# Cross-attention of a decoder layer: one bias instruction for four units, eight score buffers, queries as pairs of heads

## The chip, the cores and the metric

The kernel runs on one core of a Trainium2 chip. The metric is the device time of one execution in microseconds. Three timed runs of the kernel before gave 881.31, 881.44 and 889.11; the median is 881.44.

## The reference

Two decoder layers over tokens X of 4 x 256 by 256 features. Layer 0: retention with 16 heads of 16, then cross-attention over a memory of 4 x 512 tokens, then a mixture of experts. Layer 1: a time mix, a read of the memory, and a feed-forward part. A normalisation stands after each. The change is in the cross-attention of layer 0 and at its two edges. It flattens the batch: all 1024 queries see all 2048 memory tokens. Queries, keys and values are rounded to 8-bit integers, and so are the probabilities:

```python
s = max(|q|) / 127;  q = round(q / s)            # the same for keys and values
p = softmax(q @ k.T * scale)                     # 16 heads, 1024 x 2048 each
p = round(p / (max(p) / 255)) * (max(p) / 255)   # per row
out = p @ v
```

Here the exponential of a row is computed as exp(s*x - s*max(x) + ln 255) and stored as uint8, so that the largest becomes 255; the sum of the row is taken before the rounding.

## The kernel before, in words

`front` does the retention and prepares keys (`kT`), values (`V`) and queries (`qT`); `attend` does the attention; `mixture` begins the experts. Each is a block of its own: the next begins when all engines are through. Every engine has its own program and they meet at semaphores; the order within an engine is written out by hand.

**Attention.** There are 4 batches (i) of two tiles of 128 queries, and 16 heads: 32 units (u) per batch, 128 in all, and each unit is 128 queries against 2048 keys. For one unit:

- TensorE, `scores` (L1225): two halves of 1024 columns, each of two matmuls of 512 columns, into the two halves of `pS`. The contraction runs over 128 partitions. A head has 16 features, held three times in 64 partitions (keys in three parts, 48 of them used), and two heads share a slice of `kT`; the query slice of a head has zeros in the other head's 64 partitions.
- VectorE, `take` (L1297): copies a half from PSUM to `sc` and takes its largest value along; then `maximum` (L1303) of the two halves and `bias` (L1309), each one step behind, so that they never wait for the instruction just before. `take` of half 0 waits until ScalarE has read the unit four back, since `sc` has R = 4 buffers.
- ScalarE, `exps` (L1376): the exponential of 2048 columns with this bias, to uint8.
- SyncE, `turn` (L1181): a transposing DMA of pairs of bytes, `pr` to `pk`.
- GpSimd, `expand` (L1197): casts the bytes to bf16, `pk` to `pt`.
- TensorE, `values` (L1236): 16 matmuls with 16 columns, LV = 7 units behind the scores, between the two halves of them.
- VectorE, `finish` (L1316, L1317): after 16 units, division by the row sums.

Batch 0 is written out; batches 1 to 3 are a hardware loop (`Fori(1, B)`) on TensorE, VectorE, ScalarE and SyncE. GpSimd has the last batch outside. After the scores, seven units of values are left, and between them TensorE turns and projects the finished batches (`turn`, L1257; `project`, L1267), while VectorE adds them to X, takes statistics and normalises (L1349, L1485, L1511). The last unit but one is cast by ScalarE (L1388), the last by GpSimd.

**Preparation of queries.** For each batch VectorE rounds them and copies them three times into `qst` (L1002), TensorE turns 16 heads of two tiles, 32 transposes of 128 x 128 (L718), into two banks by turns, and ScalarE copies each bank to `qT` (L477), four copies a batch. `qT` [128, 16 heads, 1024] also holds the decay table D of the retention (L852), which is why its first copy waits for the retention's end. X of a batch is turned (L697), copied (L467) and multiplied by the query weights (L704), and VectorE takes the result (L984); batches 2 and 3 do this at the very end, one after the other.

**Start of the experts.** TensorE turns the rows of biases (L1633), ScalarE copies them (L1781), and only then TensorE turns the first tokens (L1647), which ScalarE copies too (L1795).

## Time and profile before

| | |
|---|---|
| median of three runs | 881.44 us |
| the profiled execution | 876.81 us, of which 875.1 are its span |
| PE, matmuls | 692.5 us, 79% |
| DVE | 715.5 us, 82% |
| ACT | 471.5 us, 54% |
| POOL | 325.3 us, 37% |
| granted clock of TensorE, mean | 0.889 |

PE is TensorE, DVE VectorE, ACT ScalarE, POOL GpSimd, SP SyncE. The granted clock is a share of 2.4 GHz; at any moment it is 0.5 or 1. The attention lasts from about 216 us to 556 us, the preparation lies before it, the experts after. The busy share of matmuls counts modelled ends, and a row's bracket says how long the engine had been idle before it and who released it.

### The profile page before, as it was taken

What the parts mean: (1) busy time and instruction counts of PE and PEld (TensorE: products, weight loads), DVE (VectorE), ACT (ScalarE), POOL (GpSimd) and SP (SyncE); (2) the same over time, 40 slices, a digit from 0 to 9 for tenths busy, and PEclk for the clock granted to TensorE, in tenths of its full rate; (3) what the DMA queues carried; (4) which work ended last, traced back from release to release, by engine and by line L of the source; (5) the groups of instructions that cost most, each with busy time, mean ns of one, the idle gap of its engine ahead of it and who ended that gap; (6) DMA issues with size and microseconds to landing.
All of it is one profiled execution on the core that took longest, in us unless ns stands there. A gap on an engine that the chain in (4) does not pass through costs nothing. (4 is left out here: it accounts for less than half of the span.)

```text
span 875.1 us, 15009 instructions
## 1 busy us (share of the span) xinstructions
PE 692.5 (79%) x5049; PEld 423.5 (48%) x5091; DVE 715.5 (82%) x1573; ACT 471.5 (54%) x576; POOL 325.3 (37%) x234
## 2 busy tenths in 40 slices
PE   5999998945767677666666777889999999799764
PEld 4677776644133333323332334656555656577542
DVE  1869678793999999989998999488777688878864
ACT  5143231443788888878887888322323232126653
POOL 4002122240477777767776777300000011222110
PEclk9999897986787978868888678999999999999987
DMA  7200000400455556545555555730000000000000
GB/s 200 89 26 1 1 1 1 120 1 0 78 106 108 104 102 110 104 91 107 107 98 97 103 105 106 208 118 1 0 1 0 1 0 1 1 1 1 1 24 25
DMA packets 153563, 51.42 MB, mean 59 GB/s; under 512 B 137662, under 2 KB 152602, under 8 KB 153498
## 3 DMA queue, kind: packets, MB, share of 16 engines
q1 hardware_dynamic: 152954, 50.11, 27.1%
q8 instruction: 31, 0.51, 0.2%
q10 hardware_dynamic: 544, 0.52, 0.2%
q14 instruction: 34, 0.28, 0.1%
HBM read 16.01 MB, written 1.05 MB: 19 GB/s over the span
## 5 line engine op out<-in xcount | busy, mean ns | idle before, releaser
L1297 DVE TENSOR_SCALAR_CACHE_REDUCE att_sc<-att_pS 128x1024 f32<-128x1024 f32 x256 | 310.1, 1215 | 5.6 <-ACT att_pr L1376 4.7
L1376 ACT ACTIVATE att_pr<-att_sc,att_nb,sq_all 128x2048 uint8<-128x2048 f32 x128 | 268.0, 2094 | 53.3 <-DVE att_nb L1309 53.3
L1197 POOL CAST att_pt<-att_pk 128x2048 bf16<-128x2048 uint8 x127 | 240.6, 1897 | 105.3 <-DMA att_pk<-att_pr 103.7
L1225 PE MATMUL att_pS<-kT,qT 128*128 128x512 bf16 x470 | 185.2, 477 | 100.0 <-DVE att_sc L1297 90.5
L1225 PEld LDWEIGHTS att_pS<-kT,qT 128*128 (+1 forms) x512 | 31.0, 101 | 183.3 <-issue 124.4
L1236 PEld LDWEIGHTS att_pO<-V,att_pt 128*128 128x128 bf16 x2048 | 75.9, 101 | 47.2 <-issue 28.6
L1497 POOL TENSOR_SCALAR rstd<-mv 128x2 f32<-128x2 f32 (+2 forms) x25 | 8.4, 337 | 213.4 <-DVE mv L1489 213.3
L1236 PE MATMUL att_pO<-V,att_pt 128*128 128x16 bf16 x2048 | 73.3, 172 | 2.1 <-POOL att_pt L1197 2.1
L1791 ACT ACTIVATE moe_h<-moe_pU,bcol 128x512 f32<-128x512 f32 x32 | 22.0, 688 | 93.0 <-PE moe_pU L1665 93.0
L1665 PE MATMUL moe_pU<-moe_xT,wup 128*128 128x512 f32 x128 | 60.6, 596 | 0.3 <-ACT moe_xT L1795 0.3
L1690 PE MATMUL moe_pE<-wdn,moe_hh 128*128 128x256 f32 x192 | 47.5, 392 | 3.7 <-DVE moe_xt L1883 3.7
L1690 PEld LDWEIGHTS moe_pE<-wdn,moe_hh 128*128 128x128 f32 x192 | 36.9, 195 | 21.4 <-issue 15.1
L1864 DVE SCALAR_TENSOR_TENSOR moe_az<-moe_pZ,bcol,moe_h 128x512 f32<-128x512 f32 x32 | 24.0, 749 | 27.0 <-ACT moe_tz L1809 26.9
L463 ACT ACTIVATE fr_oF<-fr_pA 128x256 f32<-128x256 f32 x16 | 6.2, 386 | 64.1 <-PE fr_pA L594 64.1
L852 DVE TENSOR_TENSOR fr_ret<-fr_pS,qT 128x768 f32<-128x768 f32 x32 | 30.6, 956 | 8.8 <-PE fr_pS L579 8.2
L369 POOL TENSOR_SCALAR fr_vs<-fr_vs 128x32 f32<-128x32 f32 x4 | 1.2, 310 | 91.8 <-DVE fr_vs L885 91.8
L1673 PE MATMUL moe_pZ<-moe_h,wsw 128*128 128x512 f32 x64 | 33.3, 602 | 0.9 <-DVE moe_az L1864 0.9
L1665 PEld LDWEIGHTS moe_pU<-moe_xT,wup 128*128 128x128 f32 x128 | 23.9, 192 | 20.5 <-issue 18.8
L1883 DVE SCALAR_TENSOR_TENSOR moe_xt<-moe_pE,moe_w,moe_xt 128x256 f32<-128x256 f32 x80 | 33.1, 476 | 0.5
L1809 ACT ACTIVATE moe_tz<-moe_pZ,moe_bswh 128x512 f32<-128x512 f32 x32 | 22.0, 688 | 19.8 <-PE moe_pZ L1673 19.8
L594 PE MATMUL fr_pA<-fr_ret,fr_vext 128*32 128x128 f32 x384 | 28.2, 284 | 1.1 <-DVE fr_ret L852 1.1
L581 PE MATMUL fr_pS<-fr_qs,fr_ks 32*128 32x256 f32 x128 | 23.9, 450 | 3.8 <-DVE fr_vext L843 3.2
(305 smaller groups left out, 1219.2 us busy)
## 6 DMA issues: line engine op xcount, KB each, us to landing
wdn<-in_ctx SPq DMA_DIRECT2D x4, 512.0 KB, 4.3
att_pk<-att_pr SPq DMA_TRANSPOSE x128, 3.1
ffn_wf<-in_L_ffn_w_gating SPq DMA_DIRECT2D x2, 1024.0 KB, 6.0
mem<-in_ctx SPq DMA_DIRECT2D x4, 512.0 KB, 9.3
ffn_wf<-in_L_ffn_w_linear SPq DMA_DIRECT2D x1, 1024.0 KB, 9.5
out<-X SPq DMA_DIRECT2D x4, 256.0 KB, 2.1
X<-in_x SPq DMA_DIRECT2D x1, 768.0 KB, 8.9
wup<-in_L_ffn_Wup SPq DMA_DIRECT2D x2, 384.0 KB
```

What stands on the lines that cost most here:

```text
L594: last = nc.tensor.matmul(pF[o, min(part, 1), :], vext[:, part // 2, h, :], r, start=(part < 2), stop=(part != 1))
L852: nc.vector.tensor_tensor(out=ret[:, p % 2, :, :], in0=pS[:, 2 * (p % 2):2 * (p % 2) + 2, 0:S + P], in1=D[:, h:h + 3:2, :], op=ALU.mult).t ...
L1197: nc.gpsimd.tensor_copy(pt[:, r, :].rearrange("p (j b q) -> p j b q", b=2, q=P), pk[:, r, :, :].bitcast(U8).rearrange("p j (q b) -> p j b ...
L1225: last = nc.tensor.matmul(pS[:, half, n * 512:(n + 1) * 512], qT[:, h, bass.ds((2 * i + c) * P, P)], kT[:, h // 2, k0:k0 + 512], start=Tru ...
L1236: last = nc.tensor.matmul(pO[:, c, h * HD:(h + 1) * HD], pt[:, u % R, k * P:(k + 1) * P], V[:, k, h * HD:(h + 1) * HD], start=(k == 0), st ...
L1297: nc.vector.tensor_scalar(sc[:, r, half * HK:(half + 1) * HK], pS[:, half, :], 1.0, None, ALU.mult, ALU.max, accum_out=mx[:, r, half:half ...
L1376: nc.scalar.activation(pr[:, r, :], sc[:, r, :], ACT.Exp, bias=nb[:, r:r + 1], scale=sq[:, bass.ds(gu, 1)], accum_out=den[:, c, h:h + 1]). ...
L1665: last = nc.tensor.matmul(pU[:, k % 2, :], wup[:, c, n, :], xT[:, it % 2, c, :], start=(c == 0), stop=(c == EC - 1))
L1673: nc.tensor.matmul(pZ[:, :], wsw[:, min(n, N), :], h0[:, k % 3, :], start=True, stop=True).then_inc(s_z, 1)
L1690: last = nc.tensor.matmul(o, hh[:, k % 4, t * P:(t + 1) * P], wdn[:, n, :], start=True, stop=True)
L1864: nc.vector.scalar_tensor_tensor(out=az[:, k % 2, :], in0=pZ[:, :], scalar=bcol[:, BSW + min(n, N):BSW + min(n, N) + 1], in1=h0[:, k % 3, ...
L1883: ins = nc.vector.scalar_tensor_tensor(out=x, in0=o, scalar=w[:, it % 2, t, n:n + 1], in1=x if n else X[:, ch * CT + t, :], op0=ALU.mult, ...
```

## The change

- `sc`, the maxima and the biases get eight buffers (RS); `pr`, `pk` and `pt` keep four. VectorE waits for the exponential eight units back.
- `maximum` and `bias` of each unit are replaced by three instructions for a group of four units: `largest`, `scaled`, `biases`, which are put between the first takes of the next group. The last 24 units of the last batch keep single ones, and its last four are computed right after the unit's second take.
- The values run 11 units behind the scores (LV), and in the last four units of the last batch two units of values follow each unit of scores, so that seven are left again.
- Batches 1 and 2 are written out on TensorE; on VectorE and ScalarE the loop covers batches 1 and 2 only. The last batch is written out on all but SyncE.
- Queries are turned as pairs of heads: `qT` is [128, 8, 1024], and the scores of a head use 64 partitions of it and of `kT`. D is split into halves, one of them a buffer of its own.
- GpSimd casts half of the last unit and ScalarE the other half; the normalisation of the second pair of tiles comes after the last `finish`.
- In `mixture` the first tokens are turned and copied before the biases.

The core of the diff:

```diff
@@ front: memory
-                                        in1=D[:, h:h + 3:2, :], op=ALU.mult).then_inc(s_ret, 1)
+                                        in1=Ds[h // HH][:, h % HH:h % HH + 3:2, :], op=ALU.mult).then_inc(s_ret, 1)
...
             def queries_turned(i):
                 for t in range(2):
-                    for hh in range(2):
-                        act.wait_ge(s_qTp, 4 * i + 2 * t + hh + 1)
-                        nc.scalar.activation(qT[:, hh * (H // 2):(hh + 1) * (H // 2), i * S + t * P:i * S + (t + 1) * P],
-                                             sbank(2 + hh).rearrange("p (h k) -> p h k", h=H // 2), ACT.Copy).then_inc(s_qTs, 1)
+                    act.wait_ge(s_qTp, 2 * i + t + 1)
+                    nc.scalar.activation(qT[:, :, i * S + t * P:i * S + (t + 1) * P],
+                                         sbank(2 + t).rearrange("p (h k) -> p h k", h=H // 2), ACT.Copy).then_inc(s_qTs, 1)
...
+                    for hp in range(H // 2):
+                        last = nc.tensor.transpose(sbank(2 + t)[:, hp * P:(hp + 1) * P],
+                                                   qst[:, t, 2 * hp:2 * hp + 2, :].rearrange("p a e -> p (a e)"), identb[:, :])
+                    last.then_inc(s_qTp, 1)
...
             def stage_queries(i):
...
-                    for a in range(2):
-                        dst = qst[:, t, a::2, 64 * a:64 * a + 3 * HD].rearrange("p h (r e) -> p h r e", r=3)
-                        last = nc.vector.tensor_copy(dst, qi[:, t, a::2, :].unsqueeze(2).broadcast_to([P, H // 2, 3, HD]))
+                    dst = qst[:, t, :, 0:3 * HD].rearrange("p h (r e) -> p h r e", r=3)
+                    last = nc.vector.tensor_copy(dst, qi[:, t, :, :].unsqueeze(2).broadcast_to([P, H, 3, HD]))
@@ attend
-    LV = 7
+    RS, Q = 8, 4
+    GROUPS = U // Q
+    SINGLE, PROMPT = U - 24, U - 4
+    LV = 11
...
+        def half_unit(u, part):
+
+            r, j = u % R, range(KT // 2)[part * KT // 4:(part + 1) * KT // 4]
+            j = slice(j[0], j[-1] + 1)
+            return (pt[:, r, :].rearrange("p (j b q) -> p j b q", b=2, q=P)[:, j],
+                    pk[:, r, :, :].bitcast(U8).rearrange("p j (q b) -> p j b q", b=2)[:, j])
...
+            for u in range(U - 2):
+                expand(B - 1, u)
+            norm.rsqrt(pool, G[0])
+            pool.wait_ge(s_tr[(U - 1) % R], 16 * uses(B - 1, U - 1) + 16)
+            pool.wait_ge(s_pv, U * B - R)
+            nc.gpsimd.tensor_copy(*half_unit(U - 1, 0)).then_inc(s_ex, 1)
+            norm.rsqrt(pool, G[1])
...
-                    last = nc.tensor.matmul(pS[:, half, n * 512:(n + 1) * 512], qT[:, h, bass.ds((2 * i + c) * P, P)],
-                                            kT[:, h // 2, k0:k0 + 512], start=True, stop=True)
+                    rows = slice(64 * (h % 2), 64 * (h % 2 + 1))
+                    last = nc.tensor.matmul(pS[:, half, n * 512:(n + 1) * 512], qT[rows, h // 2, bass.ds((2 * i + c) * P, P)],
+                                            kT[rows, h // 2, k0:k0 + 512], start=True, stop=True)
...
+            def last_batch(i):
+
+                LEFT = 7
+                more = U - (LV - LEFT)
+                for u in range(U):
+                    scores(i, u, 0)
+                    v = u - LV + max(0, u - more)
+                    back(values, i, v + LV, LV, False)
+                    scores(i, u, 1)
+                    if u >= more:
+                        values(i, v + 1)
+
             batch(0, True)
-            with pe.Fori(1, B) as i:
+            for i in range(1, B - 1):
                 batch(i)
+            last_batch(B - 1)
...
+            def largest(i, k):
+                gg, s = group(i, k)
+                dve.wait_ge(s_mx, 2 * Q * gg + 2 * Q)
+                nc.vector.tensor_reduce(out=mq[:, s], in_=mx[:, s, :], axis=AX.X, op=ALU.max).then_inc(s_max, 1)
+
+            def scaled(i, k):
+                gg, s = group(i, k)
+                dve.wait_ge(s_max, gg + 1)
+                nc.vector.tensor_tensor(out=nb[:, s], in0=mq[:, s], in1=nsq[:, bass.ds(Q * gg, Q)], op=ALU.mult).then_inc(s_scl, 1)
+
+            def biases(i, k):
+                gg, s = group(i, k)
+                dve.wait_ge(s_scl, gg + 1)
+                nc.vector.tensor_scalar(nb[:, s], nb[:, s], LN255, None, ALU.add).then_inc(s_nb, 1)
...
+            def batch(i, first=False, single=U, prompt=U):
+
                 for u in range(U):
+                    k, n = u // Q, u % Q
                     take(i, u, 0, first)
-                    back(maximum, i, u, 1, first)
+                    if u <= single + 1:
+                        if n == 0:
+                            before(largest, i, k, first)
+                        if n == 1:
+                            before(biases, i, k, first)
+                    if single < u <= prompt:
+                        maximum(i, u - 1)
                     take(i, u, 1, first)
-                    back(bias, i, u, 1, first)
+                    if u <= single and n == 0:
+                        before(scaled, i, k, first)
+                    if single < u <= prompt:
+                        bias(i, u - 1)
+                    if u >= prompt:
+                        maximum(i, u)
+                        bias(i, u)
...
-            for tiles in G:
-                norm.apply(dve, tiles, tile, tile)
+            norm.apply(dve, G[0], tile, tile)
             finish(B - 1, 1)
+            norm.apply(dve, G[1], tile, tile)
@@ mixture, TensorE
-            pe.wait_ge(s_w, moe["loaded"])
-            nc.tensor.transpose(pG[:, 0:NB], brow[0:NB, :], ident[0:NB, 0:NB]).then_inc(s_bc, 1)
-            pe.wait_ge(s_bcr, 1)
...
+            pe.wait_ge(s_w, moe["loaded"])
             pe.wait_ge(s_half, 1)
             turn_tokens(0)
+            nc.tensor.transpose(pG[:, 0:NB], brow[0:NB, :], ident[0:NB, 0:NB]).then_inc(s_bc, 1)
```

## Rows read from the trace of the kernel before

**Rows 1.** Busy time by engine, then clock, DMA share, GB/s: attention, 216 to 544 us.

```profile
216.00:544.00 328.00, 229.61 (x2446) 101.26 (x2486) 321.55 (x780) 275.55 (x252) 236.30 (x125) 0.80 0.54 101
```

**Rows 2.** Groups of lines by form: out, in, count, busy us, mean ns, idle before.

```profile
L1297 DVE TENSOR_SCALAR_CACHE_REDUCE att_sc<-att_pS 128x1024 f32<-128x1024 f32 x256 | 310.1, 1215 | 5.6 <-ACT att_pr L1376 4.7 <-PE att_pS L1225 0.9
...
L1236 PE MATMUL att_pO<-V,att_pt 128*128 128x16 bf16 x2048 | 73.3, 172 | 2.1 <-POOL att_pt L1197 2.1
...
L1309 DVE TENSOR_SCALAR att_nb<-att_mx,att_nsq 128x1 f32<-128x1 f32 x128 | 26.7, 209 | 0.0
```

**Rows 3.** The tile of scores: durations min, median, max in ns, first and last start.

```profile
L1297 DVE TENSOR_SCALAR_CACHE_REDUCE att_sc<-att_pS x256: 1207/1214/1225, 216.8 to 542.7; 128x1024 f32<-128x1024 f32 x128
```

**Rows 4.** Timeline, start of the attention: start us, duration us, instruction, idle before.

```profile
216.81 1.22 DVE L1297 TENSOR_SCALAR_CACHE_REDUCE att_sc<-att_pS 128x1024 f32<-128x1024 f32 x1 [0.93 <-PE att_pS L1225]
217.97 1.22 DVE L1297 TENSOR_SCALAR_CACHE_REDUCE att_sc<-att_pS 128x1024 f32<-128x1024 f32 x1
218.10 2.18 PE L1225 MATMUL att_pS<-kT,qT 128*128 128x512 bf16 x4 [0.58 <-DVE att_sc L1297]
```

**Rows 5.** Timeline, attention at both clocks, batch 2.

```profile
401.11 0.60 PE L1225 MATMUL att_pS<-kT,qT 128*128 128x512 bf16 x2 [0.75 <-DVE att_sc L1297]
...
406.68 1.23 DVE L1297 TENSOR_SCALAR_CACHE_REDUCE att_sc<-att_pS 128x1024 f32<-128x1024 f32 x1
...
406.80 1.03 PE L1225 MATMUL att_pS<-kT,qT 128*128 128x512 bf16 x2 [0.16 <-DVE att_sc L1297]
...
407.95 1.22 DVE L1297 TENSOR_SCALAR_CACHE_REDUCE att_sc<-att_pS 128x1024 f32<-128x1024 f32 x1
...
408.10 1.01 PE L1225 MATMUL att_pS<-kT,qT 128*128 128x512 bf16 x2
...
409.16 1.21 DVE L1297 TENSOR_SCALAR_CACHE_REDUCE att_sc<-att_pS 128x1024 f32<-128x1024 f32 x1
```

**Rows 6.** Timeline of TensorE in the retention: a*b is rows by columns of the array.

```profile
111.63 0.70 PE L581 MATMUL fr_pS<-fr_qs,fr_ks 32*128 32x256 f32 x4
112.16 0.39 PE L579 MATMUL fr_pS<-fr_qs,fr_ks 32*128 32x128 f32 x4
112.48 0.85 PE L594 MATMUL fr_pA<-fr_ret,fr_vext 128*32 128x128 f32 x12
```

**Rows 7.** Timeline where batches meet: first take of batch 1, then before batch 2.

```profile
296.43 1.22 DVE L1297 TENSOR_SCALAR_CACHE_REDUCE att_sc<-att_pS 128x1024 f32<-128x1024 f32 x1
...
372.63 2.09 ACT L1376 ACTIVATE att_pr<-att_sc,att_nb,sq_all 128x2048 uint8<-128x2048 f32 x1 [0.36 <-DVE att_nb L1309]
...
379.75 1.23 DVE L1297 TENSOR_SCALAR_CACHE_REDUCE att_sc<-att_pS 128x1024 f32<-128x1024 f32 x1 [2.37 <-ACT att_pr L1376]
```

**Rows 8.** Timeline, end of the attention: last bias, last exponential, normalisation, last cast.

```profile
544.20 0.21 DVE L1309 TENSOR_SCALAR att_nb<-att_mx,att_nsq 128x1 f32<-128x1 f32 x1
544.22 2.09 ACT L1376 ACTIVATE att_pr<-att_sc,att_nb,sq_all 128x2048 uint8<-128x2048 f32 x1 [0.28 <-DVE att_nb L1309]
...
546.32 2.08 ACT L1376 ACTIVATE att_pr<-att_sc,att_nb,sq_all 128x2048 uint8<-128x2048 f32 x1
...
552.26 2.95 DVE L1511 TENSOR_SCALAR X<-X,mv,rstd 128x256 f32<-128x256 f32 x4
552.69 2.05 POOL L1197 CAST att_pt<-att_pk 128x2048 bf16<-128x2048 uint8 x1
```

**Rows 9.** Timeline, end of the preparation of queries.

```profile
189.39 0.69 DVE L901 TENSOR_TENSOR fr_y<-fr_pY,fr_xr 128x512 f32<-128x512 f32 x1 [1.20 <-PE fr_pY L630]
...
205.25 0.69 DVE L984 TENSOR_TENSOR fr_qf<-fr_pS,rows 128x512 f32<-128x512 f32 x1 [7.27 <-PE fr_pS L704]
...
213.42 1.94 ACT L477 ACTIVATE qT<-fr_pS 128x1024 bf16<-128x1024 bf16 x2 [0.21 <-PE fr_pS L718]
```

**Rows 10.** Timeline, first instructions of the experts on TensorE.

```profile
556.43 0.21 PE L1633 MATMUL moe_pG<-ident,brow 22*128 22x22 f32 x1 [1.07 <-PEq L1111]
...
556.92 1.81 PE L1647 MATMUL moe_pX<-ident,X 128*128 128x128 f32 x8 [0.28 <-ACT bcol L1781]
```

More of the change, by code:

```diff
@@ L414, in decays @@
                 for h in heads:
-                    last = nc.scalar.activation(D[:, h, 0:S], diff[:, :], ACT.Exp, scale=decay[:, h:h + 1])
+                    last = nc.scalar.activation(Ds[h // HH][:, h % HH, 0:S], diff[:, :], ACT.Exp, scale=decay[:, h:h + 1])
                 return last
@@ L1207, in _ @@
                     expand(i, u)
-            for u in range(U):
-                if u != BY_SCALAR:
-                    expand(B - 1, u)
-                if u == BY_SCALAR:
-                    for tiles in G:
-                        norm.rsqrt(pool, tiles)
+            for u in range(U - 2):
[5 more added lines that the diff above has]
+            norm.rsqrt(pool, G[1])
         @block.tensor
@@ L1291, in take @@
             def take(i, u, half, first=False):
-                gu, r = U * i + u, u % R
+                gu, r = U * i + u, u % RS
                 dve.wait_ge(s_sc, 2 * gu + half + 1)
-                if half == 0 and not (first and u < R):
-                    dve.wait_ge(s_pr, gu - R + 1)
+                if half == 0 and not (first and u < RS):
+                    dve.wait_ge(s_pr, gu - RS + 1)
                 nc.vector.tensor_scalar(sc[:, r, half * HK:(half + 1) * HK], pS[:, half, :], 1.0, None, ALU.mult, ALU.max,
@@ L1298, in take, with group @@
                                         accum_out=mx[:, r, half:half + 1]).then_inc(s_mx, 1)
-            def maximum(i, u, first=False):
-                gu, r = U * i + u, u % R
-                dve.wait_ge(s_mx, 2 * gu + 2)
-                nc.vector.tensor_reduce(out=mx[:, r, 2:3], in_=mx[:, r, 0:2], axis=AX.X, op=ALU.max).then_inc(s_max, 1)
-            def bias(i, u, first=False):
-                gu, r = U * i + u, u % R
-                dve.wait_ge(s_max, gu + 1)
-                nc.vector.tensor_scalar(nb[:, r:r + 1], mx[:, r, 2:3], nsq[:, bass.ds(gu, 1)], LN255,
-                                        ALU.mult, ALU.add).then_inc(s_nb, 1)
+            def group(i, k):
+                return GROUPS * i + k, slice(Q * k % RS, Q * k % RS + Q)
@@ new lines, in maximum, with bias @@
+            def maximum(i, u):
+                r = u % RS
+                dve.wait_ge(s_mx, 2 * (U * i + u) + 2)
+                nc.vector.tensor_reduce(out=mq[:, r:r + 1], in_=mx[:, r, :], axis=AX.X, op=ALU.max).then_inc(s_max1, 1)
+            def bias(i, u):
+                gu, r = U * i + u, u % RS
+                dve.wait_ge(s_max1, u - SINGLE + 1)
+                nc.vector.tensor_scalar(nb[:, r:r + 1], mq[:, r:r + 1], nsq[:, bass.ds(gu, 1)], LN255,
+                                        ALU.mult, ALU.add).then_inc(s_nb1, 1)
@@ L1319, in finish, with before @@
                                         in1=den[:, c, :].unsqueeze(2).broadcast_to([P, H, HD]), op=ALU.mult).then_inc(s_o, 1)
-            def batch(i, first=False):
+            def before(f, i, k, first):
+                if k:
+                    f(i, k - 1)
+                elif not first:
+                    f(i - 1, GROUPS - 1)
+            def batch(i, first=False, single=U, prompt=U):
                 for u in range(U):
+                    k, n = u // Q, u % Q
                     take(i, u, 0, first)
-                    back(maximum, i, u, 1, first)
-                    take(i, u, 1, first)
-                    back(bias, i, u, 1, first)
+                    if u <= single + 1:
[5 more added lines that the diff above has]
+                        maximum(i, u - 1)
+                    take(i, u, 1, first)
+                    if u <= single and n == 0:
[5 more added lines that the diff above has]
+                        bias(i, u)
                     if u == LV + 1 and not first:
@@ L1332, in _ @@
             batch(0, True)
-            with dve.Fori(1, B) as i:
+            with dve.Fori(1, B - 1) as i:
                 chain.enter(i - 1, 2)
                 batch(i)
-                chain.leave(B - 1)
-            maximum(B - 1, U - 1)
-            bias(B - 1, U - 1)
+                chain.leave(B - 2)
+            batch(B - 1, single=SINGLE, prompt=PROMPT)
             def turned(n):
@@ L1358, in _ @@
             added(2)
-            for tiles in G:
-                norm.apply(dve, tiles, tile, tile)
+            norm.apply(dve, G[0], tile, tile)
             finish(B - 1, 1)
+            norm.apply(dve, G[1], tile, tile)
         @block.scalar
@@ L1380, in _ @@
                 exps(0, u, True)
-            with act.Fori(1, B) as i:
+            with act.Fori(1, B - 1) as i:
                 for u in range(U):
                     exps(i, u)
-            u, r = BY_SCALAR, BY_SCALAR % R
+            for u in range(U):
+                exps(B - 1, u, single=SINGLE)
+            u, r = U - 2, (U - 2) % R
             act.wait_ge(s_tr[r], 16 * uses(B - 1, u) + 16)
@@ L1741, in _ @@
             last.then_inc(s_y, 1)
+            pe.wait_ge(s_bcr, 1)
             gates(0)
```

68 lines of the change are left out of this document (37 added, 31 removed).

## The prediction

> **What bounds the kernel now.** I read the page's busy shares first, where no engine is full over the span, then the busy time and granted clock of stretches, then the groups of lines, and then the timeline of the few places that the change touches. In the attention stage one engine is full: of the 328 us from 216 to 544 VectorE is busy for 99%, ScalarE and GpSimd for less, and the mean granted clock of TensorE is 0.80 [rows 1]. The groups of lines say what VectorE does there: 256 copies of 1024 score columns out of PSUM ("takes", L1297), and two tiny instructions for each unit of 2048 columns, a maximum (L1303) and a bias (L1309) [rows 2]. The other engines wait for these in turn.
>
> **The pace of VectorE.** Start to start, a take that is followed by the maximum costs 1.21 us (407.95 to 409.16) and one followed by the bias 1.265 (406.68 to 407.95) [rows 5], so a unit costs 2.475. The whole stage agrees: 127.5 units are 315.6 of the 325.9 us from the first take to the last [rows 3], and two gaps (below) and seven divisions of finished heads fill the rest. The first two takes of the stage have nothing between them: 216.81 to 217.97, 1.16 us [rows 4]. The next interval, also bare, is 1.21, but there the take waits: the matmuls that fill the buffer again start at 218.10 and need 1.03 at the low clock. So the bare take is worth 1.16 and the two tiny instructions cost 0.05 and 0.105, the latter half of its own 209 ns.
>
> **Takes and biases.** For four units the change leaves eight takes with three tiny instructions between them: five bare intervals of 1.16, one with the grouped maximum (1.21, as L1303), two with the scaling and the addition (1.265 and 1.24, nearest to L1309; bounds 1.16, if all hides, and 1.37, a bare take and the whole 209 ns of L1309 [rows 2]). That is 9.52 against 4 x 2.475 = 9.90. It holds for 26 groups, since the last 24 units of the last batch keep one bias each: 26 x 0.385 = **-10.0 us** if only VectorE set the pace.
>
> **TensorE beside it.** At 2.4 GHz a fill of one of the two score banks is two matmuls in 0.60 us (401.11), at 1.2 GHz 1.03 (406.80) [rows 5]. The mean of 0.80 means that 40% of the stage runs at the low level. There fill 0 starts at 406.80, the sums over values come next, fill 1 starts 1.30 later at 408.10, and its take another 1.06 later at 409.16, at the very moment that VectorE is free [rows 5]. With bare takes it is no longer so. A fill starts 1.29 after the take that frees its bank (216.81 to 218.10 [rows 4]), take 1 of the next unit can start 1.30 + 1.06 later, so at 3.65 after take 0, and take 0 repeats after 2.36 at the least. Followed for a few units this alternates between 2.36 and 2.45, on average 2.405, and 2.425 with the tiny ones.
>
> The scores are also computed on 64 partitions instead of 128, and the sums over values that stand between two fills stay on 128, so the array changes its form twice in a unit. The trace of before has such changes in the retention: four L581 and four L579 (both 32*128) and then L594 (128*32) follow each other, with 0.53 and 0.32 us to the next kind [rows 6]. L581 has twice the columns of L579; if going on cost the same with and without a change of form, 128 columns would be worth 0.21 and going on 0.11 each time. So a change costs at least nothing and at most about the whole 0.11; I take 0.05, the middle. Each change is added to the cold path alone: the mean is 2.405 + s for two changes of s each in two units, so 2.475 with the tiny ones. At 2.4 GHz the fills end 0.4 us before VectorE wants them, and nothing is lost. The Trainium skill (TensorEngine Tiling (Array Packing), Key Properties) says that a change of tiling mode, not of the tile alone, drains TensorE. These rows show no more than 0.11; a full drain is a rival below. So 42 of the 104 units lose 0.095 each of what VectorE gains, 4.0 us, and takes and biases bring **-6.0**; in the last 24 units the changes cost 10 cold units 0.03, **+0.3**.
>
> **The gap between batches.** VectorE stands still for 2.37 us between batch 1 and 2 [rows 7] and once more between batch 2 and 3, but not between 0 and 1, where the code is straight (the take at 296.43 has no idle time before it). The trace names ScalarE's exponential as releaser. What the take waits for by the code is the one four units back, and that one began at 372.63 and was over at 374.7, before the idle time began at 377.4. What the two places have in common is the loop's jump. The diff takes the last batch out of the loops of VectorE, ScalarE and GpSimd, so one jump of two goes: **-2.45**. The Trainium skill (Runtime: NRT & Kernel Launch, Instruction fetch mechanics) has a taken branch pay a fetch of its target. By that rule, the trace agrees, with 2.4 us. If the attribution to ScalarE were right, eight buffers would take away both gaps, -4.9. ScalarE now has a jump of its own inside a stretch in which it works in bursts: four exponentials of 2.10 [rows 8] take 8.4 of every 9.52 us, and the score buffer that they free is wanted 3.4 us after the first has ended. That covers a jump of 2.4.
>
> **The end of the stage.** The last four biases are computed at once after their takes, and each then waits for its maximum: after the last take, which ends at 544.0, the bias starts at 544.20 and another 0.1 to 0.2 follow before a take could, 0.3 for a pair, so 4 x 0.15 = **+0.6** over the present 0.155 [rows 8]. The last exponential can start at once instead of behind the one before it; it now ends at 548.4, 4.4 us after the last take, then 2.5 after it, and the last cast, 2.05 us on GpSimd [rows 8], is halved. Little of these 3 us reaches the end. VectorE's own chain runs through the projection of three batches to 552.26, then normalises four tiles (2.95) and finishes the last heads (about 0.7, until about 556.1). The new order is two tiles 1.48, finish 0.7, two tiles 1.48, which ends at 555.9 by the old clock. **-0.2**; bounds 0 and -3.
>
> **The queries' layout.** Transposes and their copies are halved: two copies of 0.97 per batch instead of four (L477) [rows 9]. At the end of the preparation nothing else runs: the last pair starts at 213.42 and ends at 215.36, and it and its start-up go, **-2.15**. For batch 2 thirty-two transposes, the later half of which waits for copies, stand ahead of L697, L467 and L704, for which VectorE waits 7.27 until 205.25; sixteen fewer let L697 start two copies earlier: **-2.0**. For batch 1 the second pair delays the copy of L459, and VectorE waits 1.20 at 189.39, of which half: **-0.6**. Batch 0 hides behind VectorE. Four staging copies become two double ones, which saves their start-up: **-0.1** in all, at most 0.3. Nothing else in front grows: the decay table only lies in two places. Sum -4.9; between -2.2, the last alone, and -6.
>
> **The start of the experts.** The tokens are turned at once instead of after a transpose and a copy of biases (556.43 to 556.92 [rows 10]): **-0.5**, since TensorE then works without a pause to 559.9. The unrolled code of TensorE costs nothing, as batch 0 runs unrolled too; if its fetching stalled, VectorE would wait.
>
> **The sum.** -6.0 + 0.3 - 2.45 + 0.6 - 0.2 - 4.9 - 0.5 = -13.2 us (the parts as rounded above). The profiled execution took 876.81 us, 4.6 less than the median of 881.44, a spread that I take over unchanged: 863.6 for such an execution, **868 us** for the median.
>
> **Rivals.** (a) A bare take isn't 1.16 but 1.21, the first interval being special. Then a group gives 0.17, not 0.385, VectorE brings -4.4 and TensorE is no bound: about 870. For it: only one bare interval is free of a wait; against: each take's reading of its accumulator starts 1.14 to 1.16 after the take. Chance 0.13.
> (b) Nothing at all from takes, because ScalarE or TensorE becomes the bound in the bursts: -7.2, 874. Against it is ScalarE's 2.10 below 2.38. Chance 0.15.
> (c) No price for the change of form, and the clock stays high more often as TensorE has less idle time: -17, 864. Chance 0.15.
> (d) Slower: in form for 64 rows the array drains at each change, by the 172 ns that the shortest matmul lasts [rows 2] and some 30 of restart, and with half the rows idle the granted clock stays at 0.5 all through the stage (the first 10 us of it are at about 0.6 now). Then a unit costs 2.405 + 0.2 + 0.02 = 2.625 for 104 units, +15.6, and 0.17 more for 24, +4.1; with -7.4 of the rest that is +12, 894. It decides from 0.11 us for a change on, at that clock; at the present clock even 0.2 leaves a gain of 5. Chance 0.07. The full drain of the Trainium skill's page is the first half of this rival.
>
> **Chances.** The forecast, 865 to 871, has 0.5. The measurement of this kernel can tell about 1%, 8.8 us, from no change. Faster by more (below 872.6) are the forecast, (c) and (a), 0.78, less 0.05 for their own spread: 0.73. Slower by more needs (d) in full: 0.05. The rest, 0.22. The range of 8 in 10 leaves out (d) and the end beyond (c): 860 to 878.
>
> **What would show it.** Takes with nothing between them 1.16 apart where the pair of matmuls lasts 0.60, and intervals of up to 1.29 before half 1 where it lasts 1.03; attention from the first take to the last in about 318 us; one gap of 2.4, between batch 1 and 2; the first take 4.8 us earlier than now; a mean clock near 0.8; the end of the stage not shorter by more than 1 us. A first-to-last of 325 or waits for TensorE before most takes would prove me wrong.

## The result and the profile after

The kernel after takes **919.35 us** (median of four runs, 909.59 to 930.27) against 881.38 for the kernel before on the same chip. The forecast was 868. In some executions, whatever the edit, the granted clock behind the attention is lower (0.91 to 0.93 instead of 0.95 or 0.96) and that stretch takes 327 to 334 us instead of 317 to 319, so the ratios leave the longest runs out (two of the four of after), and the experiments are compared by their attention as well as by their time. The ratio of after to before is 1.031, with a 95% interval of 1.019 to 1.043. The profiled execution of after took 909.64 us, 32.8 more than the 876.81 of before.

The page of the kernel after, its first lines (busy time, share and instructions of each engine; then TensorE's granted clock in 40 slices of the span):

```profile
span 907.8 us, 14239 instructions
PE 777.3 (86%) x5027; PEld 415.5 (46%) x5027; DVE 747.3 (82%) x1435; ACT 454.9 (50%) x569; POOL 319.7 (35%) x234
PEclk9999997865555555555555555799999999899987
```

The clock is at 0.5 in every slice that lies wholly in the attention. The same stretch as [rows 1]:

```profile
216.00:544.00 328.00, 281.48 (x2139) 82.55 (x2140) 320.18 (x568) 237.56 (x227) 207.10 (x110) 0.50 0.53 90
```

VectorE is still busy for 98% of the time, but TensorE's matmuls, ScalarE's instructions and GpSimd's casts in it are 10 to 13% fewer than in [rows 1]. So VectorE is still the engine that is full, and what the others wait for comes more slowly. The groups of lines say with what (busy us and mean ns of one, then the idle time before them):

```profile
L1325 DVE TENSOR_SCALAR_CACHE_REDUCE att_sc<-att_pS 128x1024 f32<-128x1024 f32 x256 | 305.7, 1218 | 8.7 <-PE att_pS L1239 6.7
L1335 DVE TENSOR_REDUCE att_mq<-att_mx 128x4 f32<-128x8 f32 x26 | 4.1, 156 | 0.0
L1340 DVE TENSOR_TENSOR att_nb<-att_mq,att_nsq 128x4 f32<-128x4 f32 x26 | 29.0, 1116 | 0.0
L1345 DVE TENSOR_SCALAR att_nb<-att_nb 128x4 f32<-128x4 f32 x26 | 21.1, 810 | 0.0
L1355 DVE TENSOR_SCALAR att_nb<-att_mq,att_nsq 128x1 f32<-128x1 f32 x24 | 5.0, 209 | 0.1
```

The takes last as long as in [rows 2]. The grouped maximum (L1335) is as short as was forecast. The scaling (L1340) and the addition (L1345), on four columns, last about a whole microsecond, five to seven times as long as the maximum beside them; the single bias (L1355), on one column, keeps its 209 ns.

By stage, from the profiled executions (us; "attention" is from the first take's start to the last one's, "edge" from there to the experts' first matmul):

| kernel | first take | attention | edge | rest | granted clock 216 to 544 |
|---|---|---|---|---|---|
| before | 216.8 | 325.9 | 13.7 | 318.7 | 0.80 |
| after | 212.4 | 362.8 | 13.3 | 319.3 | 0.50 |

The whole difference of the spans, 32.7, is -4.4 in front, **+36.9 in the attention**, -0.4 at its edge and +0.6 behind. The rest is the same code everywhere.

### The profile page after: what moved, and what is told of

Its sections match the earlier page's. It is cut to its first block and busy times, and to the rows that moved or that the text cites. A ratio compares the mean times of both kernels' runs of the same rounds, so it can differ in the third digit from the quotient of the medians.

```text
span 907.8 us, 14239 instructions
## 1 busy us (share of the span) xinstructions
PE 777.3 (86%) x5027; PEld 415.5 (46%) x5027; DVE 747.3 (82%) x1435; ACT 454.9 (50%) x569; POOL 319.7 (35%) x234
## 5 line engine op out<-in xcount | busy, mean ns | idle before, releaser
L1445 ACT ACTIVATE att_pr<-att_sc,att_nb,sq_all 128x2048 uint8<-128x2048 f32 x128 | 266.5, 2083 | 98.5 <-DVE att_nb L1345 95.5
L1325 DVE TENSOR_SCALAR_CACHE_REDUCE att_sc<-att_pS 128x1024 f32<-128x1024 f32 x256 | 305.7, 1218 | 8.7 <-PE att_pS L1239 6.7
L1239 PE MATMUL att_pS<-kT,qT 64*128 64x512 bf16 x512 | 259.1, 618 | 49.3 <-DVE att_sc L1325 41.7
L1209 POOL CAST att_pt<-att_pk 128x2048 bf16<-128x2048 uint8 x126 | 236.9, 1893 | 143.1 <-DMA att_pk<-att_pr 108.1
L1250 PEld LDWEIGHTS att_pO<-V,att_pt 128*128 128x128 bf16 x2048 | 65.0, 105 | 101.4 <-issue 54.3
L1239 PEld LDWEIGHTS att_pS<-kT,qT 64*128 64x128 bf16 x512 | 32.9, 107 | 170.7 <-DVE att_sc L1325 165.9
L1250 PE MATMUL att_pO<-V,att_pt 128*128 128x16 bf16 x2048 | 75.9, 175 | 0.0
L1340 DVE TENSOR_TENSOR att_nb<-att_mq,att_nsq 128x4 f32<-128x4 f32 x26 | 29.0, 1116 | 0.0
```

The source lines that it names most:

```text
L1209: nc.gpsimd.tensor_copy(pt[:, r, :].rearrange("p (j b q) -> p j b q", b=2, q=P), pk[:, r, :, :].bitcast(U8).rearrange("p j (q b) -> p j b ...
L1239: last = nc.tensor.matmul(pS[:, half, n * 512:(n + 1) * 512], qT[rows, h // 2, bass.ds((2 * i + c) * P, P)], kT[rows, h // 2, k0:k0 + 512] ...
L1250: last = nc.tensor.matmul(pO[:, c, h * HD:(h + 1) * HD], pt[:, u % R, k * P:(k + 1) * P], V[:, k, h * HD:(h + 1) * HD], start=(k == 0), st ...
L1325: nc.vector.tensor_scalar(sc[:, r, half * HK:(half + 1) * HK], pS[:, half, :], 1.0, None, ALU.mult, ALU.max, accum_out=mx[:, r, half:half ...
L1340: nc.vector.tensor_tensor(out=nb[:, s], in0=mq[:, s], in1=nsq[:, bass.ds(Q * gg, Q)], op=ALU.mult).then_inc(s_scl, 1)
L1445: nc.scalar.activation(pr[:, r, :], sc[:, s, :], ACT.Exp, bias=nb[:, s:s + 1], scale=sq[:, bass.ds(gu, 1)], accum_out=den[:, c, h:h + 1]). ...
```

## The experiments

Two theories stood against each other. **Port**: the two grouped instructions wait for GpSimd's cast, because both engines need the same way into SBUF (a port). **TensorE**: rival (d), the score matmuls on 64 rows keep the clock low and pay for each change of form, and VectorE's slow instructions are only where it shows. What led to the first was the timeline of the kernel after (start, duration, engine, line):

```profile
266.50 1.89 POOL L1209 CAST att_pt<-att_pk 128x2048 bf16<-128x2048 uint8 x1 [0.19 <-issue]
267.15 1.26 DVE L1340 TENSOR_TENSOR att_nb<-att_mq,att_nsq 128x4 f32<-128x4 f32 x1
268.33 1.21 DVE L1325 TENSOR_SCALAR_CACHE_REDUCE att_sc<-att_pS 128x1024 f32<-128x1024 f32 x1
268.58 1.89 POOL L1209 CAST att_pt<-att_pk 128x2048 bf16<-128x2048 uint8 x1 [0.19 <-DMA att_pk<-att_pr]
269.47 1.03 DVE L1345 TENSOR_SCALAR att_nb<-att_nb 128x4 f32<-128x4 f32 x1
270.54 2.10 ACT L1445 ACTIVATE att_pr<-att_sc,att_nb,sq_all 128x2048 uint8<-128x2048 f32 x1 [3.34 <-DVE att_nb L1345]
```

The cast ends at 268.39 and the scaling at 268.41; the next cast ends at 270.47 and the addition at 270.50. Each began inside a cast and ended with it, and ScalarE had waited 3.34 us for the result.

### One: the maxima in PSUM (psum_biases)

```diff
-        mq = sb("mq", [P, RS])
+        mq, ms = pT[:, 0, 0:RS], pT[:, 1, 0:RS]      # PSUM
...
-                nc.vector.tensor_tensor(out=nb[:, s], in0=mq[:, s], in1=nsq[:, bass.ds(Q * gg, Q)], op=ALU.mult)
+                nc.vector.tensor_tensor(out=ms[:, s], in0=mq[:, s], in1=nsq[:, bass.ds(Q * gg, Q)], op=ALU.mult)
-                nc.vector.tensor_scalar(nb[:, s], nb[:, s], LN255, None, ALU.add)
+                nc.vector.tensor_scalar(nb[:, s], ms[:, s], LN255, None, ALU.add)
```

> The changed kernel with one edit: the grouped maxima and the scaled maxima lie in PSUM (an unused bank), so that the scaling has one SBUF input and the addition has none; nothing else moves. Port theory: in the changed kernel the two small instructions on four columns (1116 and 810 ns on average instead of 0.2) wait for a cast that runs on GpSimd, because they need the SBUF port that the two engines share. Then both fall to about 0.2 us here, 26 x 1.6 = 42 us leave VectorE, TensorE at the low clock takes some of it back (units of about 2.53 us instead of 2.38), attention lasts about 330 us from the first take to the last instead of 363, and the time is about 877 (870 to 883). Clock theory (the low clock of TensorE is what costs): the small instructions only show time that is lost anyway, and the time stays above 900.

Measured: 879.36 us, ratio to before 0.994 (0.989 to 0.999). First the scaling and the addition in this kernel (x count: ns least/median/most), then the stretch of [rows 1]:

```profile
L1341 DVE TENSOR_TENSOR att_pT<-att_pT,att_nsq x26: 165/167/167, 224.9 to 479.2; 128x4 f32<-128x4 f32 x26
L1346 DVE TENSOR_SCALAR att_nb<-att_pT x26: 155/158/159, 226.1 to 480.4; 128x4 f32<-128x4 f32 x26
216.00:544.00 328.00, 314.97 (x2487) 97.65 (x2486) 314.86 (x650) 270.26 (x257) 237.51 (x127) 0.50 0.60 103
```

Against the same tile in the kernel after:

```profile
L1340 DVE TENSOR_TENSOR att_nb<-att_mq,att_nsq x26: 157/1334/1876, 224.2 to 513.5; 128x4 f32<-128x4 f32 x26
L1345 DVE TENSOR_SCALAR att_nb<-att_nb x26: 156/994/1648, 225.4 to 515.9; 128x4 f32<-128x4 f32 x26
```

The same instructions on the same columns, with at least one operand in PSUM, never wait: the scaling lasts 167 ns at most and the addition 159. The attention falls from 362.8 to 325.8, by 37.0, and the clock is still 0.50. The ratios say the same: from 1.031 to 0.994 are about 33 us. So this wait is the largest part by far, and it needs no help from TensorE.

### Two and three: scores on 128 rows (after_128, psum_128)

```diff
-                    rows = slice(64 * (h % 2), 64 * (h % 2 + 1))
+                    rows = slice(0, P)
```

The first is the kernel after with this, the second the kernel of experiment one with this. Both then contract over both heads of a pair, so what they compute is not the reference's result; the amount of work is the same.

> The changed kernel with the scores over all 128 partitions of the same slices (a sum over both heads of the pair, not the head's own scores); the amount of work and every wait are the same. Clock theory: with 128 rows the granted clock of the attention returns from 0.50 to about 0.8, and the time to about 870. Port theory: the clock may return, but the two small instructions keep their 1.1 and 0.8 us and the time stays at 895 to 907. If the clock stays at 0.5 although 128 rows work, it is the slower rhythm of VectorE and not the rows that lowers it.

> Both edits at once: maxima in PSUM, scores over all 128 partitions (a sum over both heads of the pair). Port and clock both mended: units of 2.38 to 2.42 us, clock about 0.8, attention about 318 us from the first take to the last, 863 to 868 us, which was the forecast. The difference to the kernel with the maxima in PSUM alone is the price of 64 rows once the port is out of the way: by the model of the cold fills 8 to 13 us.

Measured: after_128 904.49 us, 1.028 (1.019 to 1.036), attention 351.4. psum_128 859.79 us, **0.977** (0.969 to 0.986), attention 309.2. The stretch of [rows 1] in the one, then in the other:

```profile
216.00:544.00 328.00, 233.13 (x2220) 92.30 (x2218) 326.52 (x593) 245.60 (x233) 214.02 (x114) 0.76 0.54 93
```

```profile
216.00:544.00 328.00, 246.44 (x2631) 114.70 (x2631) 315.78 (x673) 274.95 (x263) 241.72 (x136) 0.85 0.62 111
```

The clock is back near its old height in both. In after_128 the scaling waits as before:

```profile
L1340 DVE TENSOR_TENSOR att_nb<-att_mq,att_nsq x26: 157/1500/1859, 226.0 to 505.3; 128x4 f32<-128x4 f32 x26
```
The four kernels make a square:

| attention, us | biases in SBUF | biases in PSUM |
|---|---|---|
| scores on 64 rows | 362.8 | 325.8 |
| scores on 128 rows | 351.4 | 309.2 |

The port costs 37.0 with 64 rows and 42.2 with 128. The 64 rows cost 11.4 beside the port's waits and 16.6 without them. The two overlap by 5.2; a likely reason, not tested by itself, is that a slow fill goes unnoticed while VectorE waits for a cast. psum_128 has both hindrances taken away, and is better than was expected of it. In it the intervals of bare takes have a median of 1.145 us (1.13 to 1.28), and those with a grouped instruction one of 1.21 to 1.22. In this piece of its timeline the takes start 1.22 us apart with the addition between them, and then 1.13 apart with nothing:

```profile
224.46 0.17 DVE L1341 TENSOR_TENSOR att_pT<-att_pT,att_nsq 128x4 f32<-128x4 f32 x1
224.53 1.21 DVE L1326 TENSOR_SCALAR_CACHE_REDUCE att_sc<-att_pS 128x1024 f32<-128x1024 f32 x1
225.67 0.16 DVE L1346 TENSOR_SCALAR att_nb<-att_pT 128x4 f32<-128x4 f32 x1
225.75 1.21 DVE L1326 TENSOR_SCALAR_CACHE_REDUCE att_sc<-att_pS 128x1024 f32<-128x1024 f32 x1
226.88 1.22 DVE L1326 TENSOR_SCALAR_CACHE_REDUCE att_sc<-att_pS 128x1024 f32<-128x1024 f32 x1
```

### Four: single biases in the kernel after (singles)

The maximum and the bias of each unit one behind it, as before, in all batches; eight buffers, 64 rows and the loop of two batches stay.

```diff
-                    if u <= single + 1:
-                        if n == 0: before(largest, i, k, first)
-                        if n == 1: before(biases, i, k, first)
-                    if single < u <= prompt:
+                    if 0 < u <= prompt:
                         maximum(i, u - 1)
...
-                    if u <= single and n == 0: before(scaled, i, k, first)
-                    if single < u <= prompt:
+                    if 0 < u <= prompt:
                         bias(i, u - 1)
```

> The changed kernel without groups: a maximum and a bias for each unit on one column, one step behind the takes, in all batches (the last four biases at once, as in the changed kernel); eight score buffers, 64 rows, the same lag of the values. Port theory: an instruction on one column doesn't take the shared port (the 24 such pairs of the changed kernel last 149 and 209 ns), so nothing waits: units of 2.56 us as at the end of the changed kernel's attention, 128 x 2.56 + 8 = 336 us, about 882. A theory that the bursts of ScalarE or the eight buffers cost the time expects bursts to be gone too, so it would also fall; the kernel with the maxima in PSUM, which keeps bursts and buffers, tells these two apart.

Measured: 881.63 us, 1.003 (0.999 to 1.008), attention 332.8, clock 0.50. The bias on one column, beside the same casts, lasts 207 to 215 ns in all its 128 cases:

```profile
L1355 DVE TENSOR_SCALAR att_nb<-att_mq,att_nsq x128: 207/209/215, 218.6 to 548.0; 128x1 f32<-128x1 f32 x128
...
380.72 1.22 DVE L1325 TENSOR_SCALAR_CACHE_REDUCE att_sc<-att_pS 128x1024 f32<-128x1024 f32 x1 [2.12 <-PE att_pS L1239]
```

So grouping costs 362.8 - 332.8 = 30.0 us as the change has it, and gives 7.0 with its operands in PSUM (325.8), of which this kernel's gap is 2.1. The second row is the gap between batch 1 and 2. It is there with eight buffers, so the buffers don't decide it.

### Five and six: the rows alone, in the kernel before (before_unrolled, before_64)

The 64 rows need TensorE's loop written out, so this was done first by itself.

```diff
-            with pe.Fori(1, B) as i:
+            for i in range(1, B):
                 batch(i)
...
-   qT[:, h, bass.ds((2 * i + c) * P, P)],  kT[:, h // 2, k0:k0 + 512]
+   qT[64 * (h % 2):64 * (h % 2 + 1), h, bass.ds(...)],  kT[64 * (h % 2):64 * (h % 2 + 1), h // 2, k0:k0 + 512]   # before_64 only
```

> The kernel before with TensorE's three looped batches written out and nothing else: the control for the next one. Every theory: the same time as the kernel before within 0.3%, clock of the attention about 0.80, attention 326 us from the first take to the last, both gaps of 2.4 us of VectorE still there. If the gaps go, they were TensorE's jump and not VectorE's.

> The same with the scores on the 64 partitions that hold the head's query (the others hold zeros), so one matmul does the same columns in the same time on half the rows; the results are those of before. Rows theory: rows alone lower the clock, so the granted clock of the attention is 0.50 here too, fills last 1.03 us, the sums between two fills cost 0.1 us more at each change of form, a unit costs 2.56 instead of 2.475 us, attention about 337 us, +11 us. Rhythm theory: the clock fell in the changed kernel because VectorE was held up and TensorE had pauses; then it stays near 0.8 here and the time is that of the control.

Measured: before_unrolled 880.43, 1.002 (0.998 to 1.007), attention 325.5; before_64 886.02, **1.010** (1.007 to 1.013), attention 335.1. The stretch of [rows 1] in the one, then in the other, and TensorE of before_64 at a low clock:

```profile
216.00:544.00 328.00, 242.34 (x2488) 101.85 (x2486) 321.02 (x783) 275.78 (x253) 236.73 (x125) 0.79 0.55 101
```

```profile
216.00:544.00 328.00, 308.75 (x2397) 91.82 (x2398) 317.87 (x762) 268.95 (x246) 230.47 (x122) 0.50 0.54 99
...
404.55 1.03 PE L1225 MATMUL att_pS<-kT,qT 64*128 64x512 bf16 x2
405.51 0.60 PE L1236 MATMUL att_pO<-V,att_pt 128*128 128x16 bf16 x16
406.04 1.03 PE L1225 MATMUL att_pS<-kT,qT 64*128 64x512 bf16 x2
```

Writing the loop out costs nothing. Sixty-four rows alone, with the same instructions in the same order, take the mean clock from 0.79 to 0.50 and cost 9.6 us of attention. The rows left out here held only zeros for the query, so it is the rows addressed that go with the clock, and not the values in them. Two fills with values between them start 1.49 us apart (404.55 and 406.04); [rows 5] have 1.30 with 128 rows at the low clock. The 0.19 are two changes of form: about **0.1 us each**.

### Seven: VectorE without its loop, in the kernel before (dve_straight)

```diff
-            with dve.Fori(1, B) as i:
-                chain.enter(i - 1, 2)
+            for i in range(1, B):
                 batch(i)
-                chain.leave(B - 1)
```

> The kernel before with VectorE's three looped batches written out, TensorE and the others looped as they were. Jump theory: both gaps of 2.4 us between batches vanish, attention 321 us from the first take to the last instead of 326, -5 us. Buffer theory (the trace's releaser: the exponential of ScalarE): the gaps stay. In the kernel with the maxima in PSUM no gap of this kind is left although VectorE still has one jump, while the kernel with single biases and eight buffers has one of 3.47, so eight buffers are not what removes it.

Measured: 876.11 us, 0.996 (0.991 to 1.002), not to be told from no change by the time alone. The attention is 320.0, 5.9 less, and both gaps between batches, the one of [rows 7] and the one between batches 2 and 3, are gone. The last two takes of batch 1 and the first of batch 2, 1.21 and 1.26 us apart:

```profile
371.64 1.22 DVE L1297 TENSOR_SCALAR_CACHE_REDUCE att_sc<-att_pS 128x1024 f32<-128x1024 f32 x1
372.85 1.22 DVE L1297 TENSOR_SCALAR_CACHE_REDUCE att_sc<-att_pS 128x1024 f32<-128x1024 f32 x1
374.11 1.22 DVE L1297 TENSOR_SCALAR_CACHE_REDUCE att_sc<-att_pS 128x1024 f32<-128x1024 f32 x1
```

In before_unrolled, where only TensorE's jump is gone, both gaps remain (2.50 and 2.72). The gap is VectorE's own jump, though the trace puts it down to ScalarE.

### Eight: casts of half the length (half_cast)

GpSimd casts half of each unit, and the sums over values take this half twice: the other half of the probabilities is left out.

```diff
-                nc.gpsimd.tensor_copy(pt[:, r, :]..., pk[:, r, :, :]...).then_inc(s_ex, 1)
+                nc.gpsimd.tensor_copy(*half_unit(u, 0)).then_inc(s_ex, 1)
...
-                    pt[:, u % R, k * P:(k + 1) * P]
+                    pt[:, u % R, (k % (KT // 2)) * P:(k % (KT // 2) + 1) * P]
```

> The changed kernel with GpSimd casting half of each unit (about 1.0 us instead of 1.9; the sums over values take the cast half twice, so half of the probabilities are left out). Port theory: the two small instructions wait for the end of a cast that is under way, so both the length of a wait and its probability halve: from 1116 and 810 ns to about 0.4 to 0.6 us on average, at most 1.1, and 20 to 28 us of the 42 come back; about 885. Without a shared port nothing changes for VectorE, since GpSimd was nowhere the bound, and the time stays at 905 to 910.

Measured: 904.03 us, 1.029 (1.023 to 1.035); attention 343.9, 18.9 less than after, which is half of the port's 37.0 and a little less than was expected. The two grouped instructions, and one of them beside its cast:

```profile
L1339 DVE TENSOR_TENSOR att_nb<-att_mq,att_nsq x26: 157/568/1004, 224.7 to 496.0; 128x4 f32<-128x4 f32 x26
L1344 DVE TENSOR_SCALAR att_nb<-att_nb x26: 157/878/1055, 225.9 to 497.5; 128x4 f32<-128x4 f32 x26
...
267.50 1.04 POOL L1209 CAST att_pt<-att_pk 128x1024 bf16<-128x1024 uint8 x1 [1.05 <-DMA att_pk<-att_pr]
267.52 0.08 DVE L1324 DVE_READ_ACCUMULATOR att_sc<-att_pS 128x1 f32 x1
267.52 1.04 DVE L1344 TENSOR_SCALAR att_nb<-att_nb 128x4 f32<-128x4 f32 x1
```

The longest of these instructions now lasts 1.06 us, about one short cast (1.04), where it lasted 1.88, about one long cast (1.89). The addition here began 0.02 after the cast and ended 0.02 after it. The wait follows the cast's length, which settles whose it is. The time came down by far less than expected (885 was the forecast): the rest of the profiled execution took 330.4 instead of 319.3, which no edit here explains.

### Nine: a version for use (padded_psum)

The maxima in PSUM as in experiment one; `qT` in the old layout with zeros, so that the scores use 128 rows and stay right; three cast buffers instead of four for the room, and GpSimd's loop written out; the buffer of the turned outputs laid over score buffer 0.

```diff
-   qT=sb("qT", [P, H // 2, T], BF16)
+   qT=sb("qT", [P, H, T], BF16)
...
+    RP = 3
+        pt = sb("pt", [P, RP, K], BF16)
+        oT = sc[:, 0, 0:2 * EC * S].rearrange("p (a n) -> p a n", a=2)
...
-            with pool.Fori(1, B - 1) as i:
+            for i in range(1, B - 1):
```

> A version meant to beat both kernels, with the reference's result: the changed kernel with the maxima in PSUM, the queries laid out as before (16 heads padded to 128 partitions, so scores on 128 rows, and the front of the kernel before), three cast buffers instead of four and the projection's buffer laid into a score buffer to make room. Port and rows theories: small instructions 0.16 us, clock 0.8 to 0.85, attention 309 us from the first take to the last as in the kernel with both edits, first take at about 216.8 as before, so 4 us above that kernel: 861 to 868 us, a ratio of 0.98 to the kernel before. If three cast buffers are too few, GpSimd waits for the sums and the end of the attention grows by 1 to 3 us.

Measured: **872.65 us** (median of 12 runs, 866.14 to 876.51), ratio to before 0.991 (0.987 to 0.996). It beats both kernels, the one before by 0.9%, and stays above the 861 to 868 that were expected. Attention 308.6, first take at 214.6, edge 16.2, rest 327.5 in the profiled execution. Its stretch of [rows 1]:

```profile
216.00:544.00 328.00, 242.85 (x2607) 111.97 (x2607) 316.29 (x670) 274.14 (x262) 242.58 (x136) 0.85 0.61 107
```

The attention has all of the gain of psum_128, and the clock is 0.85 although half of the 128 rows hold zeros. The front gives 2.3 back: the first take starts 11.58 us after the last product of the queries, as in the kernel before (11.56), where it is 9.28 in after. The edge is 16.2, above the 12.2 to 15.3 of the other kernels; which of the laid-over buffer and the three cast buffers this is wasn't tried. The rest is 327.5 where psum_128 has 317.3; this is most of what separates the two profiled executions (868.62 and 855.26).

### Ten: a longer loop body (psum_128_long)

In after, psum_biases and psum_128 the loop of VectorE still jumps once, and there is no gap (the interval of takes there is 1.15, in psum_biases 1.25), while singles, with the same loop, has one. Singles has more instructions in its body. So psum_128 was given two waits that are always met ahead of each unit, 64 in the body.

```diff
+                    for _ in range(2):
+                        dve.wait_ge(s_neg, 1)
```

> The kernel with maxima in PSUM and scores over 128 partitions (a sum over both heads of the pair), with two waits that are always fulfilled ahead of each unit on VectorE: 64 more instructions in its loop's body, no more work. What is open is why the grouped kernels show no gap at VectorE's jump. Length theory: the grouped body is short enough that the jump finds its target's code at hand; with 64 more instructions the gap of 2.4 us between batch 1 and 2 comes back. Wait theory: the gap hangs on what the single biases wait for across the jump; then it stays away here. Elsewhere the attention gets longer by at most 128 x 0.05 us, if the waits aren't hidden.

Measured, one run: 863.93 us, attention 311.5 (2.3 more than psum_128), and the interval at the jump is 1.14. The length of the body, as far as 64 waits make it, isn't what decides. What differs between singles and the grouped kernels at the jump, a maximum and a bias of the last unit that cross it, or what is fetched when, was not separated. **Why the grouped kernels lose nothing there stays open.**

## Why the prediction was wrong, step by step

- **Takes and biases (-10.0): the step that failed.** It gave the scaling and the addition 1.265 and 1.24 us with their take, at most 1.37, from L1309 in [rows 2]. In the kernel after these two cost 50.1 us of VectorE's time where 52 of 157 ns are 8.2, so 41.9 too much, 0.8 us each; the upper bound, a bare take and the whole 209 ns, had no room for a wait. The row was the wrong neighbour: L1309 works on one column. Nothing in the sum or among the rivals asked what the new instructions share with the cast on GpSimd, which is busy for 72% of the stage [rows 1]; the bound was made as if an instruction could only be as long as itself. The bound that would have held stands in [rows 1] too: 236.30 us in 125 casts are 1.89 us each, 52 times. The waits are told by the experiments: two instructions of 157 ns alone, 26 x 1.6 us longer beside the casts, 18.9 us less with casts of half the length, and 37.0 less with operands in PSUM. The Trainium skill (SBUF — State Buffer; Who interferes with whom) has VectorE and GpSimd share a pair of ports that is held for a whole instruction, needed by VectorE for two operands out of SBUF, or for copies and `tensor_scalar` in a two-port mode. By that rule, the trace agrees: 1334 and 994 ns with SBUF operands alone, 167 and 158 with one in PSUM. The Trainium skill (VectorE: DVE Perf Modes; What auto-detection actually checks) wants the outermost dimension that is longer than one even, or equal on both sides, for that mode, and a single source and destination in SBUF. The four columns that waited and the take's source in PSUM, which never did, agree. The one column that never waited (209 ns) had a second operand of a value per partition, and no run tells its number of columns from that.
- **The bare take** at 1.16, which rival (a) doubted, has a median of 1.145. Rival (a) fell; the sum was even too careful. (The rival's own sum has a slip: with all bare takes at 1.21 a group is 9.765 and gives 0.135, not 0.17.) Five bare takes at 1.14 and three with a grouped instruction at 1.215 make 9.35 a group, 14.3 us less over 26 groups. With both gaps gone (-4.9) that is 306.7 for the attention, and psum_128 has 309.2.
- **TensorE beside it (-6.0 and +0.3).** The mechanism was right and its size off twice. The change of form was taken as 0.05 and is 0.1, close to the upper bound of 0.11. The clock was left at 0.80 and fell to 0.50 with 64 rows, in each of the five kernels that have them, so all units are on the cold path and not four in ten. The clock is what rival (d) said. Its price of a change, 0.2, was twice the measured one, and the 30 ns of restart in it came from no row. psum_biases shows the point that it named: at the low clock with 0.11 a change nothing is gained, 325.8 against 325.9. But (d) isn't what made the kernel slower. Its own part, 11.4 to 16.6 us, would only have used up the gain.
- **The gap between batches (-2.45).** That it is VectorE's jump and not the buffers is shown by dve_straight and singles. That one gap of two remains was wrong: none does, for a reason that stays open. In singles, with the same loop, one gap remains as forecast, of 2.12.
- **The queries' layout (-4.9).** Behind the last product of the queries (L984, L983 in after) the step held: from its start to the first take are 11.56 us before [rows 4, 9] and 9.28 after, 2.28 less where 2.15 was forecast, and all the kernels here with either layout agree with these within 0.04. In front of it nothing is shown. The product starts at 205.25 before and at 203.09 after, but also at 202.41 in dve_straight, which has the front of before, and at 204.93 in after_128, which has the front of after. So the -2.0 and the -0.6 stay without evidence, and that the first take came 4.4 us earlier, near the forecast of 4.9, is in part luck. The two rows of after:

```profile
203.09 0.69 DVE L983 TENSOR_TENSOR fr_qf<-fr_pS,rows 128x512 f32<-128x512 f32 x1 [6.90 <-PE fr_pS L704]
...
212.37 1.23 DVE L1325 TENSOR_SCALAR_CACHE_REDUCE att_sc<-att_pS 128x1024 f32<-128x1024 f32 x1 [0.92 <-PE att_pS L1239]
```

- **The end of the stage and the experts' start (+0.6, -0.2, -0.5).** From the last take to the experts' first matmul 13.3 us instead of 13.7. Terms of this size can't be told from one execution: the same stretch takes 13.5 to 15.3 us in the kernels with the end of before, and 12.2 to 14.8 in those with the end of after.
- **ScalarE and its bursts.** Rival (b) fell as well: ScalarE waited for VectorE's grouped biases, 95.5 us in after and 43.4 still in psum_128, and never held it up. TensorE did, at the low clock: in psum_biases 31 intervals of takes with nothing or the maximum between them wait for it and last 1.41 to 1.49. ScalarE's bursts do make the casts run one after the other just when the next group's scaling comes: in after four of them take 7.41 us from 300.78, and the scaling and the addition stand at 302.49 and 303.75.
- **Rival (c)**, a higher clock without a price for the form, fell with the 0.50. A clock of 0.85 came only with 128 rows, where the form never changes.

## What to carry to other kernels

Before small instructions are put together into fewer, wider ones, ask of each new form which ports it uses and what the neighbour engine holds meanwhile: its price is its own duration or the rest of the neighbour's instruction, and the larger of the two is the bound. An instruction of 157 ns that lasts 1000 and always ends with another engine's is waiting for that engine, though the profile calls it busy; an operand moved to PSUM took 37 us of such waits away. Halving the rows of a matmul made no matmul shorter here, and cost the clock.

## What the hardware showed that was not expected

- A `tensor_tensor` and a `tensor_scalar` on four fp32 columns in SBUF wait for a GpSimd cast that began earlier, until it ends: they last up to 1.88 us instead of 0.16, and the wait counts as busy time. `tensor_reduce` of the same width (156 ns) and all takes (1.22 us) don't.
- The granted clock was 0.50 through 328 us of attention with score matmuls on 64 rows (after, psum_biases, singles, before_64, half_cast), and 0.76 to 0.86 with the same matmuls on 128 rows, also where half of the rows hold zeros (0.79 to 0.85).
- A change between 64 and 128 rows costs TensorE about 0.1 us at the low clock.
- VectorE's jump back leaves it idle for 2.1 to 2.7 us in the kernels with single biases, and nothing that can be seen in those with grouped ones.
